# Tokens dispatched to the experts in two parts, with tiles 0 to 4 walked through mixing and gating inside the attention loop

### Which function is being tuned?

```python
# x: (32, 32, 128), ctx_1024: (32, 257, 128); FFN: E = 8 experts, TOPK = 2, D = 128, F = 512
def xattn(query, key, value, wq, bq, wk, bk, wv, bv, wo, bo):   # 16 heads of 8
    q = (query @ wq.T + bq).reshape(B, SQ, H, HD).transpose(0, 2, 1, 3)
    k = (key @ wk.T + bk).reshape(B, -1, H, HD).transpose(0, 2, 1, 3)
    v = (value @ wv.T + bv).reshape(B, -1, H, HD).transpose(0, 2, 1, 3)
    attn = jax.nn.softmax(jnp.einsum('bhqd,bhkd->bhqk', q, k) / jnp.sqrt(HD), axis=-1)
    ctx = jnp.einsum('bhqk,bhkd->bhqd', attn, v).transpose(0, 2, 1, 3).reshape(B, SQ, D)
    return ctx @ wo.T + bo

def attn(u, WB, WBf, w1, w2, b):                                # a gated mix
    xf = jnp.concatenate([u[:, :1], jnp.einsum('btd,ed->bte', u[:, 1:], WB)], axis=1)
    xb = jnp.concatenate([jnp.einsum('btd,ed->bte', u[:, 1:], WBf), u[:, -1:]], axis=1)
    gamma = jax.nn.sigmoid(xf @ w1.T + xb @ w2.T + b)
    return gamma * (xf + xb) + (1.0 - gamma) * u

def ffn(inputs, gate_kernel, w0, w1, wo):                       # top-2 of 8 experts, no token dropped
    weights, selected = jax.lax.top_k(inputs @ gate_kernel, 2)
    weights = softmax(weights)
    out = sum(weights[c] * ((silu(x @ w0[e_c]) * (x @ w1[e_c])) @ wo[e_c]) for c in range(2))

x = x + xattn(layernorm(x), ctx_1024, ctx_1024, ...)
x = x + attn(layernorm(x), ...)
return x + ffn(layernorm(x), ...)
```

### Which lines change?

Tokens are dispatched in two parts, tiles 0 to 2 and tiles 3 to 7, each with its own table, planes and slots: 13 and 17 slot tiles. Tiles 0 to 4 walk through the output product, both layer norms, the mix and the gate's logits inside the attention loop, one step of a tile at a set number of batches behind that tile's attention; the ranks and slots of part 0 are made in the loop as well, and its first rows are gathered there. Tiles 5 to 7 take these steps, and part 1 its dispatch, one step at the end of each of the first eleven slot tiles. The mix is reformulated: both projections of a tile are summed in PSUM from one padded, turned copy of the tile, with the gate's column beside it; first and last queries come from a masked product. The gate's sigmoid is made from a tanh on ScalarE and an affine on VectorE, as are the weights of the chosen two. The expert weights are kept and copied as before. The planes of part 0 are read back and stored within the expert loop. The products that only kept the clock up are gone.

```diff
-SLOT_TILES = (TOPK * TOK + E * 127) // 128
+
+
+WALK = 5
+PARTS = ((0, 3), (3, NT))
+PART_TILES = tuple(hi - lo for lo, hi in PARTS)
+PART_ROWS = tuple(TOPK * 128 * n for n in PART_TILES)
+PART_SLOTS = tuple((rows + E * 127) // 128 for rows in PART_ROWS)
+PART_FROM = (0, PART_SLOTS[0])
+MOST_TILES, MOST_SLOTS = max(PART_TILES), max(PART_SLOTS)
+SLOT_TILES = sum(PART_SLOTS)
+NO_ROW = TOPK * TOK
...
+        def walks(b):
+
+            steps = {}
+            for i in range(WALK):
+                for name, behind in (("wo", 8), ("turn1", 10), ("mix", 11), ("turn2", 14), ("logits", 15)):
+                    if b == BPT * i + behind:
+                        steps[name] = i
+            return steps
+
+        MIX_VECTORS_AT, RANKS_AT, SLOT_ROWS_AT = 9, 25, 28
...
+            def store_rows(g):
+
+                lo, hi = PARTS[g]
+                sp.wait_ge(twin_ready, (PARTS[0][1], WALK + 1)[g])
+                sp.wait_ge(row_w_ready, TOPK * (g + 1))
+                sp.wait_ge(consts_ready, 12)
+                rows = PART_ROWS[g] // TOPK
+                for c in range(TOPK):
+                    sp.dma_start(table[g][rows * c:rows * (c + 1), :].rearrange("(t p) r -> p t r", p=128),
+                                 rows_tok[:, lo:hi, c, :]).then_inc(table_stored[g], 16)
...
+            def normalise1(i):
+
+                pool.wait_ge(var1_ready, i + 1)
+                own(pool.tensor_tensor(rstd[:, i:i + 1], var_eps[:, i:i + 1], minus_half[:, i:i + 1], ALU.pow))
+                pool.tensor_scalar(norm_tok[:, i, :], x1_tok[:, i, :], mean_var[:, i, 0:1], rstd[:, i:i + 1],
+                                   ALU.subtract, ALU.mult).then_inc(norm1_ready, 1)
...
+            def gather(s):
+
+                if s in PART_FROM:
+                    pool.wait_ge(table_stored[PART_FROM.index(s)], 16 * (TOPK + 1))
+                    pool.wait_ge(slot_row_ready, PART_FROM.index(s) + 1)
+                if s >= SLOT_BUFS:
+
+                    pool.wait_ge(slot_turned, s - SLOT_BUFS + 1)
+                    pool.wait_ge(meta_kept, s - SLOT_BUFS + 1)
+                pool.indirect_dma_start(slot_sb[s % SLOT_BUFS][:], None, table[part_of(s)],
+                                        bass.IndirectOffsetOnAxis(slot_row[:, s:s + 1], 0)
+                                        ).then_inc(slot_in[s % SLOT_BUFS], 16)
...
+                if b == RANKS_AT + 1:
+                    row_weights(0)
+                if b == SLOT_ROWS_AT:
+                    rows_in_tiles(0)
+                if b == B - 1:
+                    gather(0)
+                    gather(1)
...
+            def gates(t, nth):
+
+                act.wait_ge(gate_log_ready, nth)
+                act.wait_ge(mix_ready, 3)
+                act.activation(gate_tanh[:, t], gate_in_log[:, t], ACT.Tanh, scale=0.5, bias=half_b[:]
+                               ).then_inc(gate_ready, 1)
...
+            def mix_products(i, dst):
+
+                for m in range(2):
+                    pe.matmul(dst[:, 0:D + 1], z_tile(i, m), mix_sb[:, m, :], start=(m == 0), stop=(m == 1))
+                return pe.matmul(dst[:, D + 1:D + 3], edge_tile(i).rearrange("p k q -> p (k q)"), vec_sb[:, V_W12],
+                                 start=True, stop=True)
...
+            def walk_products(b):
+
+                steps = walks(b)
+                if "mix" in steps:
+                    pe.wait_ge(z_ready, steps["mix"] + 1)
+                    pe.wait_ge(edge_ready, steps["mix"] + 1)
+                    mix_products(steps["mix"], o_bank[:, 128:128 + D + 3])
+                if "logits" in steps:
+                    i = steps["logits"]
+                    pe.wait_ge(x3_ft_ready, i + 1)
+                    pe.wait_ge(gate_in, 16)
+                    pe.matmul(o_bank[:, 264:264 + E], norm_ft[:, tile(i)], gate_sb[:], start=True, stop=True)
+                if "turn2" in steps:
+                    i = steps["turn2"]
+                    pe.wait_ge(x3_ready, i + 1)
+                    pe.transpose(o_bank[:, 256:384], rows_tok[:, i, 0, 0:D], ident[:])
+                if "wo" in steps:
+                    i = steps["wo"]
+                    pe.wait_ge(att_ready, i + 1)
+                    pe.matmul(o_bank[:, 384:512], att_ft[:, tile(i)], w_sb[:, W_O], start=True, stop=True)
+                if "turn1" in steps:
+                    i = steps["turn1"]
+                    pe.wait_ge(norm1_ready, i + 1)
+                    pe.transpose(o_bank[:, 384:512], norm_tok[:, i, :], ident[:])
+                if b == MIX_VECTORS_AT:
+                    pe.wait_ge(mix_in, 16 * 2)
+                    for m in range(2):
+                        pe.matmul(o_bank[:, 128 + 2 * m:130 + 2 * m], mix_back_sb[:, m, :], vec_sb[:, V_W12],
+                                  start=True, stop=True)
+                if b == RANKS_AT:
+                    ranks(0, o_bank[:, 384:512])
+                if b == SLOT_ROWS_AT:
+                    slot_rows(0, o_bank[:, 384:512])
...
+            def end_part(s):
+
+                late = range(WALK, NT)
+                if s == 0:
+                    pe.wait_ge(x1_kept, WALK + 1)
+                    output_product(NT - 1, NT)
+                elif s == 2:
+                    pe.wait_ge(norm1_ready, WALK + 1)
+                    for t in late:
+                        last = pe.transpose(bank[7][:, tile(t - WALK)], norm_tok[:, t, :], ident[:])
+                    last.then_inc(turned1, 1)
+                elif s == 3:
+                    pe.wait_ge(z_ready, WALK + 1)
+                    pe.wait_ge(edge_ready, WALK + 1)
+                    for t in late:
+                        last = mix_products(t, bank[6][:, (D + 3) * (t - WALK):(D + 3) * (t - WALK + 1)])
+                    last.then_inc(mixed_done, 1)
+                elif s == 6:
+                    pe.wait_ge(x3_ready, WALK + 1)
+                    for t in late:
+                        last = pe.transpose(bank[7][:, tile(t - WALK)], rows_tok[:, t, 0, 0:D], ident[:])
+                    last.then_inc(turned2, 1)
+                elif s == 7:
+                    pe.wait_ge(x3_ft_ready, WALK + 1)
+                    for t in late:
+                        last = pe.matmul(bank[7][:, 384 + E * (t - WALK):384 + E * (t - WALK + 1)], norm_ft[:, tile(t)],
+                                         gate_sb[:], start=True, stop=True)
+                    last.then_inc(logits_done, 1)
+                elif s == 8:
+                    ranks(1, bank[6]).then_inc(ranks_done, 1)
+                elif s == 10:
+                    slot_rows(1, bank[6]).then_inc(slot_row_done, 1)
+                elif s == PART_SLOTS[0] + 1:
+                    pe.wait_ge(slot_row_ready, 2)
+                    pe.wait_ge(slot_ft_ready, PART_SLOTS[0])
+                    for bk, lo, hi in ((4, LATE_LO, LATE_MID), (6, LATE_MID, LATE_HI)):
+                        pe.matmul(bank[bk][:, 0:128 * (hi - lo)], ident[:], x2_tok[:, lo:hi, :].rearrange("p t d -> p (t d)"),
+                                  start=True, stop=False, skip_group_check=True)
...
+            def keep_mixed(tiles, src):
+
+                first = slice(tiles[0], tiles[-1] + 1)
+                dve.wait_ge(mix_ready, 3)
+                for t in tiles:
+                    part = src[:, (D + 3) * (t - tiles[0]):(D + 3) * (t - tiles[0] + 1)]
+                    dve.scalar_tensor_tensor(out=mixed_in[:, t, :], in0=norm_tok[:, t, :], scalar=minus_inner[:],
+                                             in1=part[:, 0:D], op0=ALU.mult, op1=ALU.add)
+                own(dve.tensor_tensor(gate_parts[:, first, :],
+                                      src[:, 0:(D + 3) * len(tiles)].rearrange("p (t c) -> p t c", c=D + 3)[:, :, D:D + 3],
+                                      edge_mask[:].unsqueeze(1).to_broadcast([128, len(tiles), 3]), ALU.mult))
...
+            def mixed_rows(tiles, nth):
+
+                first = slice(tiles[0], tiles[-1] + 1)
+                dve.wait_ge(gate_ready, nth)
+                own(dve.tensor_scalar(gamma[:, first], gate_tanh[:, first], 0.5, 0.5, ALU.mult, ALU.add))
+                dve.wait_ge(sum_kept, nth)
+                for t in tiles:
+                    last = dve.scalar_tensor_tensor(out=x2_tok[:, t, :], in0=mixed_in[:, t, :], scalar=gamma[:, t:t + 1],
+                                                    in1=u_x1[:, t, :], op0=ALU.mult, op1=ALU.add)
+                own(last)
+                statistics(x2_tok, tiles, x2_var_ready)
...
+            def read_walks(b):
+
+                steps = walks(b)
+                if "mix" in steps:
+                    i = steps["mix"]
+                    keep_mixed(range(i, i + 1), o_bank[:, 128:128 + D + 3])
+                if "logits" in steps:
+                    i = steps["logits"]
+                    dve.tensor_copy(logits_sb[:, i, :], o_bank[:, 264:264 + E]).then_inc(logits_kept, 1)
+                if "wo" in steps:
+                    i = steps["wo"]
```

(156 more changed lines are left out.)

629 lines of the change are left out of this document (310 added, 319 removed).

### Where does the old version spend its time?

The page is one execution under the profiler, slowest core; times in us unless marked ns, Lnnn a source line. Parts: engine busy times, 40 slices in busy tenths (PEclk is TensorE's granted clock), DMA queues, the critical chain, the costliest instruction groups (busy, mean ns, idle before and its releaser), DMA issues.

```text
span 242.0 us, 6373 instructions
## 1 busy us (share of the span) xinstructions
PE 216.6 (90%) x2091; PEld 176.4 (73%) x2091; DVE 155.2 (64%) x515; ACT 138.3 (57%) x420; POOL 121.1 (50%) x256
## 2 busy tenths in 40 slices
PE   7899999999999999999776998257999999999980
PEld 7667778777777777777553485125999999999970
DVE  2588769877776868787546356873556555555812
ACT  2368898879888888988813313203455444455300
POOL 2754374655556462723444414037477776675303
PEclk9999999999999999999999799759999999999997
DMA  6695324060605700000000000622021111122053
GB/s 191 239 317 167 124 60 163 0 219 0 200 25 152 240 0 4 4 0 4 0 3 1 0 3 0 149 29 55 25 45 45 48 45 45 46 42 38 13 175 88
DMA packets 12609, 18.17 MB, mean 75 GB/s; under 512 B 1823, under 2 KB 8227, under 8 KB 12578
## 3 DMA queue, kind: packets, MB, share of 16 engines
q1 hardware_dynamic: 10738, 14.64, 19.4%
q0 software_dynamic: 1408, 2.58, 4.8%
q10 hardware_dynamic: 432, 0.54, 0.7%
HBM read 14.07 MB, written 4.01 MB: 75 GB/s over the span
## 4 chain that ended last, share of the span: by engine, by line
PE 76%; DVE 10%; DMA 5%; issue 2%; ACT 2%; POOL 2%; POOLq 1%; SPq 0%; ACTq 0%; DVEq 0%
PE bank L903 16%; PE bank L751 11%; PE bank L741 9%; PE bank L723 9%; PE bank L913 8%; PE bank L781 8%; PE bank L725 6%; PE bank L832 2%; DMA pt_sb<-planes 2%; PE bank L758 2%; DMA vec_sb<-vectors 1%; DVE stats L967 1%; DVE at_slot L1199 1%; PE bank L892 1%; DMA slot_sb<-table,slot_row 1%
## 5 line engine op out<-in xcount | busy, mean ns | idle before, releaser
L601 ACT ACTIVATE p_sb<-bank,neg_max 128x257 f32<-128x257 f32 x128 | 59.1, 475 | 17.8 <-DVE neg_max L1042 17.7
L1042 DVE TENSOR_REDUCE neg_max<-bank 128x1 f32<-128x257 f32 x128 | 46.7, 418 | 7.0 <-PE bank L741 6.5
L903 PE MATMUL bank<-slot_ft,w_now 128*128 128x128 f32 x368 | 47.5, 276 | 0.9 <-ACT w_now L660 0.6
L903 PEld LDWEIGHTS bank<-slot_ft,w_now 128*128 128x128 f32 x368 | 44.6, 192 | 1.5 <-issue 0.9
L610 ACT ACTIVATE pt_sb<-bank 128x512 f32<-128x512 f32 x64 | 35.0, 612 | 0.3 <-PE bank L751 0.3
L751 PE MATMUL bank<-ident,p_sb 128*128 128x128 f32 x256 | 33.3, 273 | 0.8 <-ACT pt_sb L610 0.8
L455 POOL TENSOR_TENSOR o_half<-o_masked 128x64 f32<-128x64 f32 x32 | 10.2, 319 | 46.5 <-DVE o_masked L1071 46.5
L751 PEld LDWEIGHTS bank<-ident,p_sb 128*128 128x128 f32 x256 | 28.9, 141 | 1.4 <-ACT p_sb L601 1.1
L535 POOL DMA_INDIRECT planes<-y_sb,y_row x21 | 22.0, 1049 | 15.7 <-DVE slot_meta L1218 9.6
L516 POOL DMA_INDIRECT slot_sb<-table,slot_row x23 | 22.6, 981 | 10.6 <-issue 6.7
L1264 DVE TENSOR_TENSOR hid_ft<-silu_sb,bank 128x512 f32<-128x512 f32 x23 | 15.8, 688 | 16.2 <-PE bank L903 16.2
(11 more groups left out here) (178 smaller groups left out, 317.9 us busy)
## 6 DMA issues: line engine op xcount, KB each, us to landing
w_sb<-w SPq DMA_DIRECT2D x8, 512.0 KB, 5.0
ctx_sb<-ctx_keys SPq DMA_DIRECT2D x7, 512.0 KB, 3.9
wo_sb<-wo SPq DMA_DIRECT2D x8, 256.0 KB, 5.1
table<-rows_tok SPq DMA_DIRECT2D x2, 520.0 KB
planes<-zero_rows SPq DMA_DIRECT2D x2, 512.0 KB, 6.8
pt_sb<-planes SPq DMA_DIRECT2D x4, 256.0 KB, 4.8
out<-norm_tok SPq DMA_DIRECT2D x2, 256.0 KB, 2.3
x_tok<-x SPq DMA_DIRECT2D x1, 448.0 KB, 4.9
```

The source lines that it names most:

```text
L601: act.activation(p_sb[b % 2][:, g, :], s_bank[g][:, 0:SKV], ACT.Exp, bias=neg_max[b % 2][:, g:g + 1], accum_out=sum_last[:, 0, b, g:g + 1] ...
L903: last = pe.matmul(bank[2 * m + s % 2][:, tile(c)], w01_now[s % 2][:, m, tile(c)], slot_ft[s % 2][:], start=True, stop=True)
L1042: dve.tensor_reduce(neg_max[b % 2][:, g:g + 1], s_bank[g][:, 0:SKV], AX.X, ALU.max, negate=True).then_inc(max_ready, 1)
```

### How fast was the old version?

| what | value |
| --- | --- |
| time, median of 3 runs | 241.06 us (240.97 to 242.88) |
| profiled execution, its own time | 243.69 us |
| its span | 242.0 us |
| mean granted clock of TensorE in it | 0.966 of full speed |
| PE busy | 216.6 us (90%) |
| PE weight loads busy | 176.4 us (73%) |
| VectorE (DVE) busy | 155.2 us (64%) |
| ScalarE (ACT) busy | 138.3 us (57%) |
| GpSimd (POOL) busy | 121.1 us (50%) |
| share of the chain of waits on PE, DVE, DMA | 76%, 10%, 5% |

### What did the forecast say?

TensorE was taken as full in the attention loop and slot tiles, VectorE mostly at 6 to 8 tenths in the loop; 241 - 39.5 + 19.5 + 12 + 11.5 - 1 = 243.5, with in-order waits 245 us, range 233 to 256.

### Faster or slower?

Slower: a run takes 12.1% more time than it did.

The changed kernel takes 272.02 us (median of 10 runs), the kernel before 242.86 us in the same runs: a ratio of 1.1214, 95% interval 1.1156 to 1.1271. It is 12% slower, far outside the predicted 233 to 256 us. The profiled execution took 271.2 us; its span is 269.5 us, 27.5 us more than the span of before.

What follows compares the result with a forecast made beforehand.

Steps and rivals of the forecast that it cites:

- waits of engines that run in order: Whole kernel: waits of an engine that runs in order make the time rather more than the summed 243.5 us, 245.
- The gain: Between last spread and first expert product: of 40.5 us, about 1 us stays, so some 39.5 us leave the path.
- The slot tiles: Expert loop: each part rounds up its slots, 13 + 17 tiles in place of 23, adding 19.5 us of full TensorE time.
- The late tiles among the slot tiles: Three late tiles between expert products: 7 us TensorE work, 17 us VectorE work, one stall for rows; 11.5 us added.
- The loop: Attention loop with five tiles: about 24 us more VectorE work against some 18 us free; with unevenness 12 us more.
- The tail: End of the kernel: reads back five tiles, not eight; 1 us less.

### Why was the prediction wrong?

The prediction was 245 us with a range of 233 to 256, as the sum 241 - 39.5 + 19.5 + 12 + 11.5 - 1 = 243.5, with 1.5 more for waits of engines that run in order; measured were 272 us.

**The main cause.** The change took 39.7 us off the path between the loop and the experts, and paid for it in three places: 30.4 us in the first thirteen slot tiles, 20.4 in the further slot tiles, 17.9 in the loop. The further slot tiles were forecast: with 10 slot tiles in the second part in place of 17 the kernel took 250.1 us, 21.1 less. What the prediction missed is the price of the late tiles' steps between the first thirteen slot tiles: with these left out the kernel took 249.1 us, 22.1 less, where 11.5 had been counted. Over half of that was one decision on order, ScalarE's copy of the next gate weights behind the late step: with only this order swapped the kernel took 259.2 us, 12.1 less. The sum forecast 2.5 us more than before and the spans show 27.5; of the 25 us between, 18.9 lie in the first thirteen slot tiles and 5.9 in the loop.

**The gain: right.** It was said that the expert products would follow the last spread after about 1 us, worth 39.5 us. The traces show 40.5 us before and 0.8 after, 39.7.

**The slot tiles: right.** 13 + 17 tiles in place of 23, each at full price, 19.5 us. The 21.1 us measured by taking them out agree within the runs' scatter, and the second part's tiles run at 2.79 us in the trace.

**The late tiles among the slot tiles: the step that failed.** The prediction counted 11.5 us, as work: 7 us on TensorE, 17 on VectorE in gaps of about 1 us a tile, and one stall for the second part's rows. Against 2.79 us a tile, the first thirteen slot tiles alone took 66.7 - 36.3 = 30.4 us more. Leaving the late steps out brought them to 43.3, so 23.4 of the 30.4 are theirs; the other 7.0 are a 3.7 us wait for the second part's first rows, which stays without the late steps, and a lower clock in the first tile and behind that wait. The work was counted too high, if anything: VectorE was busy 12.5 us less without the late steps, where 17 were counted, and TensorE's late products take about 4.1 us in the trace, where 7 were. What was priced far too low, at 1.5 us in all, is that the engines run in order. ScalarE stands nowhere in this term. It looks free (it is busy 17.8 us in the 63.7 us after the first product), but its copy of the next gate weights stood behind a late step, and that step waited up to 4.27 us: three times for VectorE's part of the late step, which came behind VectorE's own work on the slot tile and behind products of TensorE, and once for TensorE's late turn. So TensorE's own next product hung on a chain over the other engines: 1.71, 2.90, 1.41 and 2.53 us of standing still. With the copy ahead of the step these four waits shrank to 0.31 us together and the thirteen tiles to 52.2 us. The Trainium skill, page "PSUM — Partial Sum Buffer", section "Engine vs sequencer instructions", says that the queues of ScalarE, VectorE and GpSimd are strict FIFO; the trace agrees, with a weight copy of 0.63 us held 4.27 us behind a tanh of 0.21 us.

**The clock: not counted.** The prediction charged TensorE's work at full clock throughout. The granted clock was 0.86 in the mean over the first thirteen slot tiles, and 0.95 with the copy moved. Behind the last two of the four waits it was 0.50 and 0.53; there the products of one slot tile took 5.45 us in place of 2.79. So the waits cost more than their own length: with the copy moved 8.2 us of waits went, and with them about 4.3 us of products at the lower clock. The thirteen tiles became 14.5 us shorter; 1.5 of these are the first tile's, which ran at 0.50 in one execution and at 1.00 in the other ahead of any of the waits, so that they are not the order's.

**The loop: right in kind, a third too small.** The prediction counted 12 us, from VectorE's load; from the start to the end of the last spread it was 17.9. The load itself was counted about right: VectorE was busy 20.6 us more from the first spread to the last, where 24 were counted. The start became 2.3 us shorter, and four groups of four batches with a walking tile took 2.0 to 2.4 us more each. The group with the first part's dispatch took 7.3 more: from 109.2 to 118.2 us VectorE was busy 8.41 of 9.00 us and TensorE only 6.74, and TensorE's long waits in the group, 1.33, 0.90 and 2.05 us, all ended with VectorE. This fits a burst of dependent small VectorE operations that stands ahead of what the attention needs; it is read from the trace and was not tested alone. The end of the loop took 4.1 more. There two gathers on GpSimd stood ahead of the copy of the last sums: with them moved behind it, the stretch between the last two spreads fell from 11.95 to 8.66 us, but the first rows then came 2.44 us late, so that 1.4 us were won up to the first expert product, and the time, 272.6 us, was no better. Dropping two of the five walking tiles (on the kernel without late steps) gave some 6 us and left a wait of 2.77 us there.

**The tail: right.** 1 us less was predicted, 1.4 us came.

### What carries over to other kernels?

Work that is laid into another stage's gaps is priced by order as well as by busy time: on each engine, what feeds the busiest engine's next instruction belongs ahead of any step that can wait, and a step that is produced and used in the same slot makes every engine on its way wait. Rounding costs are paid per part: split a padded dispatch only if the stage it hides is worth more than the padding of a further part, here 19.5 us for 8 experts. And where the busiest engine stalls, price the lower clock that follows as well as the stall.

### What did the runs show of the hardware that was not expected?

The dispatch group of the loop is the same code in the changed kernel and in five of the experiments, and took between 20.6 and 23.9 us from sixth to seventh spread. TensorE's first long wait in it and the rows of the two stretches after the sixth spread, first of the changed kernel, then of the one with ScalarE's order swapped, which takes effect only later:

```profile
111.20 1.15 PE L868 MATMUL bank<-kv_sb,qbd_sb 32*128 32x257 f32 x8 [1.33 <-DVE kv_sb L1219]
```

```profile
109.20:118.20 9.00, 6.74 (x72) 4.92 (x73) 8.41 (x32) 5.82 (x20) 5.14 (x16) 1.00 0.04 11
118.20:129.80 11.60, 9.38 (x113) 7.56 (x115) 11.19 (x46) 8.20 (x32) 4.14 (x12) 1.00 0.10 29
```

```profile
110.98 1.20 PE L868 MATMUL bank<-kv_sb,qbd_sb 32*128 32x257 f32 x8 [1.33 <-DVE kv_sb L1219]
```

```profile
109.00:118.00 9.00, 7.66 (x67) 5.85 (x68) 7.88 (x30) 5.82 (x20) 4.92 (x16) 0.81 0.04 12
118.00:132.90 14.90, 12.84 (x118) 10.48 (x116) 11.24 (x47) 8.12 (x30) 4.32 (x13) 0.77 0.08 22
```

After the same wait of 1.33 us the clock was granted in full in one execution and fell in the other, to 0.81 in the mean of the first stretch; behind a second wait, of 2.05 and 1.79 us, it was again 1.00 and 0.77. Of the 3.3 us between the two groups most lies behind the second wait. In the traces of the other four it fell as well (0.50 to 0.72 from 112 to 118 us), so that the changed kernel's trace is the only one of the six at full clock here. Some 3 us of a difference between two such kernels can come from this stretch, whatever was edited elsewhere.

One small VectorE addition of 24 elements, with both inputs in SBUF, took 1.78 us, while an addition of 64 elements into the same tile took 0.22 in the kernel before. It lies within a GpSimd operation (changed kernel, timelines of the two engines):

```profile
107.23 1.95 POOL L576 TENSOR_TENSOR scale_rows<-scales,query_ident 128x1024 f32<-128x1024 f32 x1
```

```profile
107.44 1.78 DVE L1295 TENSOR_TENSOR chosen<-pick 128x24 bf16<-128x24 f32 x1
```

Both end within 0.04 us of each other. The Trainium skill, page "SBUF — State Buffer", section "SBUF: two separate sides", says that a VectorE operation with two SBUF inputs and a GpSimd operation that reads SBUF share a port pair, and that the one that starts first blocks the other. The trace agrees with that here, and so does the one with three walking tiles, where the addition began 0.11 us behind GpSimd's operation and not 0.21, took 1.84 us and again ended 0.04 us after it. No run was made to part the two, so it is not shown by an experiment of its own.
